# A fused norm, gated attention and expert-choice block: x^T loaded beside x, and the orders of the engines changed

### What is the reference?

```
xn = layernorm(x)                                  # per row of 128, eps 1e-5
q, k = rms_norm(xn Wq^T) * gain, rms_norm(xn Wk^T) # 8 heads of 128
v, g = xn Wv^T, sigmoid(xn Wg^T + bg)
scores = q k^T / sqrt(128), causal in chunks of 64; y_in = softmax(scores) v
y_cross: state = state * gamma + k^T v over the 4 chunks, gamma = exp(sum(log g) in the chunk)
attn = (y_in + y_cross) Wo^T
probs = softmax(xn gate_w)                         # 8 experts
g, m = top_k(probs^T, 64)                          # each expert picks 64 of the 256 rows
moe = scatter_add(g * (gelu(xn[m] w1) w2))         # cast to bf16
out = x + attn + moe
```

### What does the change do?

- The first load brings x^T with the small vectors; x itself is loaded behind the two halves of the first query weights.
- x^T is centred by a product with a constant matrix (1 - 1/128 on the diagonal, -1/128 elsewhere, made on GpSimd) where the centred x was turned; the two centring operations on VectorE and the tile xc fall away. The normalised rows (xn) on GpSimd are made by subtracting the mean and multiplying by rstd in one operation.
- The first query half of tile 0 runs ahead of the logits; the statistics come behind the copies of xT on VectorE.
- The log-gate sums (DEC) go into bank 5 instead of bank 7, behind the reading of the first keys in that bank, and later in TensorE's order.
- All five orders are new.

```diff
-            sp.dma_start(xs_in[:, :], xs).then_inc(load_x, 16)
+            sp.dma_start(xts_in[:, :], xts).then_inc(load_xt, 16)
...
             for half in range(2):
                 cols = slice(half * GW // 2, (half + 1) * GW // 2)
                 sp.dma_start(wqk_in[:, 0, cols], wq_T[:, cols]).then_inc(load_q0[half], 16)
+            sp.dma_start(x_in[:, :, :], x).then_inc(load_x, 16)
             sp.dma_start(wqk_in[:, 1, 0:GW], wk_T[:, 0:GW]).then_inc(load_qk[0][1], 16)
...
-        LG, DEC, PT_B = bank[2][:, 0:HT * (H + E)], bank[7][:, 0:2 * H], bank[0][0:E, 0:T]
+        LG, DEC, PT_B = bank[2][:, 0:HT * (H + E)], bank[5][:, 0:2 * H], bank[0][0:E, 0:T]
...
+            def centred(t):
+                return pe.matmul(XT_B[t], cent[:, :], xT_in[:, t * P:(t + 1) * P], start=True, stop=True)
...
-            pe.wait_ge(pool_step, pool_at["ident"])
-            pe.wait_ge(dve_step, dve_at["xc0"])
-            done("xT0", pe.transpose(XT_B[0], xc[:, 0, :], ident[:, :]))
-            pe.wait_ge(dve_step, dve_at["xc1"])
-            done("xT1", pe.transpose(XT_B[1], xc[:, 1, :], ident[:, :]))
+            pe.wait_ge(pool_step, pool_at["cent"])
+            pe.wait_ge(load_xt, 16)
+            done("xT0", centred(0))
+            done("xT1", centred(1))
+            pe.wait_ge(act_step, act_at["cxT0"])
+            pe.wait_ge(load_q0[0], 16)
+            done("p00qa", project_half(0, 0))
             pe.wait_ge(dve_step, dve_at["cxT1"])
-            pe.wait_ge(act_step, act_at["cxT0"])
             for t in range(HT):
                 mm = pe.matmul(LG[:, t * (H + E):(t + 1) * (H + E)], xT[:, t * P:(t + 1) * P], gates_w, start=True, stop=True)
             done("logits", mm)
-            pe.wait_ge(load_q0[0], 16)
+            pe.wait_ge(load_q0[1], 16)
+            done("p00q", project_half(0, 1))
             done("p01qa", project_half(1, 0))
-            pe.wait_ge(load_q0[1], 16)
             done("p01q", project_half(1, 1))
-            done("p00qa", project_half(0, 0))
-            done("p00q", project_half(0, 1))
             pe.wait_ge(dve_step, dve_at["wl0k"])
             done("p00k", project_split(0, 0, "k"))
```

The orders, cut to what the prediction speaks of (steps of the old list, then of the new one):

```diff
 pe_steps (second head group to the first turns)
-... "pT", "decayp", "N0", "p10q", "p10k", "p11k", "T00q", "p11q", "T01k", "N1", "V10", "T01q", "T00k", "V11", ...
+... "pT", "N0", "p10q", "p11q", "p11k", "p10k", "T00q", "T01q", "T01k", "decayp", "N1", "V10", "T00k", "V11", ...
 pe_steps (experts)
-... "W1", "gather", "O12", "gates", "up1", "up2", "up3", "up0", "dn1", "dn2", "dn0", "dn3", ...
+... "W1", "gather", "gates", "O12", "up0", "up1", "up3", "up2", "dn1", "dn3", "dn2", "dn0", ...
 act_steps
-... "s10q", "q10k", "c00q", "q11k", "s11q", ...
+... "s10q", "s11q", "q11k", "c00q", "q10k", "decaye", ...
 dve_steps (start)
-"heat", "st0", "st1", "mv0", "mv1", "xc0", "xc1", "cxT1", "lxT1", "lg", "gmax", "z", "gsh", ... "wl0k", "gsum", "ginv", "probs", ...
+"heat", "cxT1", "causalb", "lxT0", "lxT1", "slot", "st0", "st1", "mv0", "mv1", "s00q", "lg", "wl0k", "z", "gmax", ... "probs", ...
 dve_steps (end of the ranking)
-... "hot0", "hot1", "decay", "cw1", "max1", "picked", "gate1", "cw0", "inv1", "gate0", "cW1", ...
+... "hot1", "hot0", "cw1", "max1", "picked", "gate0", "gate1", "inv1", "cw0", "attn1", "cW1", ...
```

More of the change, by code:

```diff
@@ L17, in norm_attention_and_expert_choice_ffn_kernel @@
     nc: bass.Bass,
-    xs: bass.AP,
+    xts: bass.AP,
+    x: bass.AP,
     wq_T: bass.AP,
@@ L57, in bc @@
         return ap.broadcast_to(list(shape))
-    pe_steps = ["xT0", "xT1", "logits", "p01qa", "p01q", "p00qa", "p00q", "p00k", "p01k", "pT", "decayp", "N0",
[4 rows of a table removed]
-    act_steps = ["cxT0", "hxT1", "hxT0", "gexp", "zexp", "zln", "wh0k", "q01q", "wh1q", "q00q", "wh1k", "q00k",
[4 rows of a table removed]
-    dve_steps = ["heat", "st0", "st1", "mv0", "mv1", "xc0", "xc1", "cxT1", "lxT1", "lg", "gmax", "z", "gsh", "zn",
[7 rows of a table removed]
[L78 to L81, removed]
+    pe_steps = ["xT0", "xT1", "p00qa", "logits", "p00q", "p01qa", "p01q", "p00k", "p01k", "pT", "N0", "p10q", "p11q",
[4 rows of a table added]
+    act_steps = ["cxT0", "hxT0", "hxT1", "q00q", "wh0k", "q01q", "wh1q", "gexp", "wh1k", "q00k", "zexp", "q01k",
[4 rows of a table added]
+    dve_steps = ["heat", "cxT1", "causalb", "lxT0", "lxT1", "slot", "st0", "st1", "mv0", "mv1", "s00q", "lg", "wl0k",
[7 rows of a table added]
+    pool_steps = ["tie0", "cent0", "cent", "ident0", "slot_i", "causal0", "mhalf", "causal2", "causal1", "later0",
+                  "var", "rstd", "ev", "ident", "xn0", "wl1k", "whole0", "part0", "lp0", "ll1", "gain", "part1",
+                  "lp1", "ll2", "whole", "left1", "lp2", "later", "xn1", "part2", "xnh", "AZ0", "tie1", "identb",
+                  "left2", "tie2", "AZ1", "xnl", "part3"]
     pe_at, act_at, dve_at, pool_at = ({name: n + 1 for n, name in enumerate(steps)}
@@ L282, in tie_break @@
                                           pattern=[[1, T]], channel_multiplier=-1)
+            done("tie0", pool.memset(tie[:, :, :], 0.0))
+            done("cent0", pool.memset(cent[:, :], -1.0 / D))
+            done("cent", pool.affine_select(out=cent[:, :], in_=cent[:, :], compare_op=ALU.not_equal, fill=1.0 - 1.0 / D,
+                                            base=0, pattern=[[-1, P]], channel_multiplier=1))
             done("ident0", pool.memset(ident[:, :], 0.0))
+            done("slot_i", pool.iota(slot_i[:, :], pattern=[[1, K]], base=0, channel_multiplier=0))
@@ L291, in _ @@
+            done("rstd", pool.tensor_tensor(rstd[:, :], var[:, :], bc(mhalf[:, :], P, HT), ALU.pow))
+            done("ev", pool.tensor_scalar(ev[:, :], var[:, :], P * RMS_EPS, 0.0, ALU.mult, ALU.add))
             done("ident", pool.affine_select(out=ident[:, :], in_=ident[:, :], compare_op=ALU.not_equal, fill=1.0, base=0,
                                                          pattern=[[-1, P]], channel_multiplier=1))
-            pool.wait_ge(dve_step, dve_at["mv1"])
-            done("var", pool.tensor_scalar(var[:, :], mv[:, :, 1], LN_EPS, 0.0, ALU.add, ALU.add))
@@ L295, in _ @@
[L295 to L314, removed]
@@ L315, in _ @@
-            done("gain", pool.tensor_scalar(gain_c[:, :], gain_in, ROOT, 0.0, ALU.mult, ALU.add))
+            done("xn0", pool.tensor_scalar(xn[:, 0, :], x_in[:, 0, :], mv[:, 0, 0:1], rstd[:, 0:1], ALU.subtract, ALU.mult))
             pool.wait_ge(act_step, act_at["wh1k"])
@@ L318, in _ @@
                                                        wqk_hl[:, 1, 0, 1 * GW:2 * GW].bitcast(fp32), ALU.subtract))
-            done("tie1", tie_break(0))
[L320 to L323, removed]
@@ L324, in _ @@
-            done("part2", pool.tensor_copy(parts[:, :, :, 1], left[:, 0, :, :]))
+            done("whole0", pool.memset(whole[:, :], 0.0))
+            pool.wait_ge(dve_step, dve_at["probs"])
+            done("part0", pool.tensor_scalar(scaled[:, :, :], probs[:, :, :], 1.0 / HALF_ONE, 0.0, ALU.mult, ALU.add))
+            pool.wait_ge(dve_step, dve_at["logg"])
+            done("lp0", pool.tensor_copy(loggp[:, :, 0, :], logg[:, :, :]))
+            done("ll1", pool.tensor_tensor(logl[:, 0, :, :], logg[:, :, :], loggp[:, :, 0, :], ALU.subtract))
@@ new lines, in _ @@
+            done("gain", pool.tensor_scalar(gain_c[:, :], gain_in, ROOT, 0.0, ALU.mult, ALU.add))
+            done("part1", pool.tensor_copy(parts[:, :, :, 0], scaled[:, :, :]))
+            done("lp1", pool.tensor_copy(loggp[:, :, 1, :], logl[:, 0, :, :]))
+            done("ll2", pool.tensor_tensor(logl[:, 1, :, :], logl[:, 0, :, :], loggp[:, :, 1, :], ALU.subtract))
+            done("whole", pool.memset(whole[0:C, :], 1.0))
+            done("left1", pool.tensor_tensor(left[:, 0, :, :], scaled[:, :, :], parts[:, :, :, 0], ALU.subtract))
@@ new lines, in _ @@
+            done("lp2", pool.tensor_copy(loggp[:, :, 2, :], logl[:, 1, :, :]))
+            done("later", pool.memset(later[C:P, 0:C], 1.0))
+            done("xn1", pool.tensor_scalar(xn[:, 1, :], x_in[:, 1, :], mv[:, 1, 0:1], rstd[:, 1:2], ALU.subtract, ALU.mult))
+            done("part2", pool.tensor_copy(parts[:, :, :, 1], left[:, 0, :, :]))
+            done("xnh", pool.tensor_copy(xn_h[:, :, :], xn[:, :, :]))
+            done("AZ0", pool.memset(AT[C:P, 0, :, 0:2, 0:C], 0.0))
+            done("tie1", tie_break(0))
@@ L471, in _ @@
             done("pT", mm)
-            pe.wait_ge(pool_step, pool_at["lp2"])
+            pe.wait_ge(load_vo[0][1], 16)
+            pe.wait_ge(load_vo[0][0], 16)
+            done("N0", value_weights(0))
+            pe.wait_ge(dve_step, dve_at["wl1q"])
+            done("p10q", project_split(1, 0, "q"))
+            pe.wait_ge(act_step, act_at["cpT"])
+            done("p11q", project_split(1, 1, "q"))
+            pe.wait_ge(pool_step, pool_at["wl1k"])
+            pe.wait_ge(dve_step, dve_at["cN0"])
+            done("p11k", project_split(1, 1, "k"))
+            done("p10k", project_split(1, 0, "k"))
```

(151 more changed lines are left out.)

140 lines of the change are left out of this document (48 added, 92 removed), and 30 rows, old and new, of tables (act_steps, dve_steps, pe_steps).

### Where does the old version spend its time?

One profiled execution on the slowest core, in us unless ns is written; L12 is line 12 of the kernel. 1 busy time (PEld: TensorE's weight loads), 2 busy tenths in 40 slices (PEclk: granted clock), 3 DMA queues, 4 the chain that ended last, 5 costly groups with the idle time before them and its releaser, 6 DMA issues.

```text
span 49.4 us, 1307 instructions; the slowest of 8 cores (48.1 to 49.4 us)
## 1 busy us (share of the span) xinstructions
PE 42.0 (85%) x486; PEld 35.5 (72%) x486; DVE 34.8 (70%) x110; ACT 31.3 (63%) x102; POOL 12.6 (26%) x41
## 2 busy tenths in 40 slices
PE   0003699999999999999999999999999999999900
PEld 0002488776886795749968679987999999899900
DVE  0017458995599999999999999999671016593820
ACT  4600619876689599999799679903999684523000
POOL 4764879878877600000000000000000000000000
PEclk9999999999999999999999999999999999999999
DMA  0555999960000489799999999998200000000011
GB/s 0 115 100 105 259 338 284 345 237 32 0 7 0 96 103 166 139 398 408 292 219 342 288 315 345 315 371 358 106 23 13 0 0 0 0 0 13 0 53 53
DMA packets 3190, 7.71 MB, mean 156 GB/s; under 512 B 360, under 2 KB 1008, under 8 KB 3184
## 3 DMA queue, kind: packets, MB, share of 16 engines
q1 hardware_dynamic: 3184, 7.62, 52.4%
HBM read 7.48 MB, written 0.14 MB: 154 GB/s over the span
## 4 chain that ended last, share of the span: by engine, by line
PE 78%; DVE 9%; DMA 6%; ACT 1%; issue 1%
PE bank L397 11%; PE bank L431 8%; PE bank L355 8%; PE bank L339 7%; PE bank L438 7%; PE bank L360 7%; PE bank L344 7%; DMA xs_in<-xs 6%; PE bank L371 4%; PE bank L386 4%; PE bank L380 2%; PE bank L457 2%; PE bank L445 2%; PE bank L349 2%; PE bank L391 2%; PE bank L403 2%
## 5 line engine op out<-in xcount | busy, mean ns | idle before, releaser
L765 DVE SCALAR_TENSOR_TENSOR ahead<-probs_row,probs,tie 128x256 bf16<-128x256 f32 x16 | 6.8, 475 | 0.0
L344 PE MATMUL bank<-wqk_hl,xT_hl 128*128 128x512 f32 x18 | 6.4, 500 | 0.0
L397 PE MATMUL bank<-vS,AT 128*128 128x128 f32 x48 | 6.1, 277 | 0.0
L397 PEld LDWEIGHTS bank<-vS,AT 128*128 128x128 f32 x48 | 5.8, 192 | 0.2
L617 ACT ACTIVATE ex<-bank,neg_max 128x64 f32<-128x64 f32 x16 | 4.4, 365 | 2.3 <-DVE neg_max L770 2.3
L744 DVE TENSOR_TENSOR qk<-bank,rn 128x512 f32<-128x512 f32 x8 | 5.0, 681 | 0.0
L355 PEld LDWEIGHTS bank<-ident,qk 128*128 128x128 f32 x32 | 3.6, 140 | 1.8 <-DVE qk L744 1.0
L344 PEld LDWEIGHTS bank<-wqk_hl,xT_hl 128*128 128x128 f32 x18 | 4.1, 237 | 0.9
L740 DVE TENSOR_REDUCE ssq<-sq 128x4 f32<-128x512 f32 x6 | 4.0, 678 | 1.1 <-ACT sq L586 1.1
L355 PE MATMUL bank<-ident,qk 128*128 128x128 f32 x32 | 4.5, 277 | 0.1
L586 ACT ACTIVATE sq<-bank 128x512 f32<-128x512 f32 x6 | 3.6, 600 | 1.4 <-PE bank L344 0.8
(11 more groups left out here) (166 smaller groups left out, 90.4 us busy)
## 6 DMA issues: line engine op xcount, KB each, us to landing
w_in<-w SPq DMA_DIRECT2D x8, 512.0 KB, 12.7
probs_row<-probs_dram SPq DMA_DIRECT2D x2, 512.0 KB, 7.1
wqk_in<-wk_T SPq DMA_DIRECT2D x2, 256.0 KB, 5.4
wv_in<-wv SPq DMA_DIRECT2D x2, 256.0 KB, 6.8
wo_in<-wo_T SPq DMA_DIRECT2D x2, 256.0 KB, 7.1
wqk_in<-wq_T SPq DMA_DIRECT2D x2, 128.0 KB, 4.1
wqk_in<-wq_T SPq DMA_DIRECT2D x1, 256.0 KB, 5.6
xs_in<-xs SPq DMA_DIRECT2D x1, 140.5 KB, 2.7
```

Of the source, the lines that this page charges most:

```text
L344: mm = pe.matmul(PJ[g][t][w][:, :], xT_hl[:, a, rows], wqk_hl[:, wi, b, cols], start=(n == 0), stop=(n == 2))
L397: mm = pe.matmul(OB[dst], AT[:, g, h, blk, :], vS[:, src, g * G + h, :], start=(first and h == 0), stop=(last and h == G - 1))
L765: return dve.scalar_tensor_tensor(out=ahead[:, t, e, :], in0=probs_row[:, e, :], scalar=probs[:, t, e:e + 1], in1=tie[:, t, :], op0=ALU.su ...
```

### How long did it take before?

| | before |
|---|---|
| time, median of 3 runs | 51.15 us (50.95 to 51.27) |
| profiled execution: time | 51.52 us |
| its span, slowest core | 49.4 us (cores 48.1 to 49.4) |
| TensorE busy | 42.0 us (85%) |
| VectorE busy | 34.8 us (70%) |
| ScalarE busy | 31.3 us (63%) |
| GpSimd busy | 12.6 us (26%) |
| chain of waits by engine | PE 78%, DVE 9%, DMA 6%, ACT 1% |
| longest waits of TensorE | 4.5 us for xc (first tile), 0.4 us for xT |

### What happened to the run time?

Run time went up by 4.7%.

| | before | after |
|---|---|---|
| time, median (4 runs each) | 51.19 us | 53.62 us (53.36 to 54.42) |
| ratio after / before | | 1.0466, 95% interval 1.0393 to 1.054 |
| profiled execution: time | 51.52 us | 54.42 us |
| its span, slowest core | 49.4 us (cores 48.1 to 49.4) | 52.3 us (cores 48.8 to 52.3) |
| chain of waits, TensorE / VectorE / DMA | 78% / 9% / 6% | 37% / 36% / 15% |

A forecast was written before the change was run, and what follows sets the result against it. The prediction took TensorE as the bound (42.0 us busy in a 49.4 us span), so an earlier start would pay. Of 0.9 us won, 0.3 was to remain: 51.15 - 0.3 = 50.85 us, range 50.2 to 51.6.

The forecast's parts named there:

- The early start: First queries on TensorE: start about 4.4 us, three halves from 6.6 end at 9.3, 0.9 us earlier than 10.21.
- The bound: Whole kernel: TensorE's start time is what can be won, provided VectorE and ScalarE keep up; TensorE holds 78% of waits.
- The first keys: After the first queries: x lands near 7.0 us, wl0k ends near 9.8, keys start 0.4 us early, not 0.9.
- The stage to the first scaled queries: Behind the first keys: the copy of the turned keys, at 19.11 us before, comes at about the same time.
- One core's landings: Loads at the start: first half of query weights about 4.4 us, second taken at 6.6, x near 7.0.
- The experts: First expert product, 35.08 us before: waits for both gate sums, 0.3 us more; decay product gone, 0.17 us less.
- The rankings: VectorE runs its 16 rankings without pause up to the copy of the gathered rows, 34.11 to 34.80 us before.
- The other side: Late x delays rstd and probabilities, rankings 0.5 us late, experts 0.7 us late: 51.85 us; slower by over 1%: 0.15.

### Why was the prediction wrong?

The main cause: the early start was not followed by early keys. x, loaded behind the first query weights, landed at 6.4 us instead of 3.1, so VectorE made statistics, scaled logits (8.8 us instead of 6.5) and then the split of the first keys' weights, which the key products on TensorE need, one behind the other. The first key product started at 9.79 us instead of 9.60 at the median of the eight cores, and at 11.89 instead of 9.82 on the latest. TensorE stood idle ahead of the keys, and on some cores (three of eight in each of two profiles of the changed kernel, the slowest core among them in the second) it then stayed at half its rate into the products of the value weights. Three edits to the new orders (GpSimd's subtraction for the second keys told to wait until VectorE has made the probabilities, the gelu table load behind the first expert product, and the constant tables for the rankings made early on GpSimd) took the kernel from 4.7% to 4.0% above the one before, within the intervals, though the stage behind the first scaled queries was then back at 31.21 us (31.14 before the change, 32.14 with it). Keeping TensorE busy in the gap as well brought it from 4.0% to 2.2%, and freeing the split from x instead brought it to 1.9%; with the loads in the changed kernel's order these are the largest effects that an edit showed, about 0.9 and 1.1 us of the 2.43. Both together gave 2.4%, no more than either, which suggests that they remove the same loss.

Point by point:

- The early start. Forecast: the first queries run from 4.4 and end at 9.3 us. They ran from 4.35 to 9.06 at the median (6.12 to 9.82 before): this step held. (The "at most 5.3" us for the landing of the second half of the weights is misread: in that row 5.3 is the median of five loads, the longest took 5.6.)
- The bound. That TensorE sets the end was true before (78% of the chain) and stopped being true: after the change the chain was 37% TensorE, 36% VectorE. The forecast named VectorE as the limit of the gain, but did not let it become the bound for a loss.
- The first keys. Forecast: x near 7.0 us, split near 9.8, keys 0.4 us early. Measured at the median: x at 6.45, split at 9.73. The step that failed is the "0.4 us early": the keys started 0.2 us late at the median core, and 0.8 and 2.1 us late at the latest core of two profiles. The 0.4 was taken against 10.21, where the chain of waits of the slowest core passes from the queries to the keys; in the timeline of that core the first key product starts at 9.65, and over the eight cores at 9.60 (median).
- The stage to the first scaled queries. The forecast took its length as before, and so had the copy of the turned keys at about the same time; the copy started 0.8 to 1.2 us later at the median core. The stage, from the split of the first keys' weights on, took longer: the probabilities' product, 0.18 us before, took 1.05 to 1.24 us on six of eight cores because GpSimd's 1.27 us subtraction ran beside it. With that subtraction moved, the stage shrank from 6.50 to 5.42 us. With that edit alone the time hardly moved (4.4% above the kernel before, 4.7% without it), since on the slowest core the scaled queries waited for TensorE's value weights too.
- TensorE's rate. The forecast left the length of the products behind the first keys as it was. On single cores the key products took 0.43 us and the value weights 0.21, on others 0.23 and 0.11, and in the second profile of the changed kernel such a core set the time. Before the change the keys had taken 0.43 on some cores too, the value weights 0.11 on all eight. The granted clock reads 1.00 in both stretches; by their spacing the two are its two levels, 512 columns in 0.43 us being 1.2 GHz. On every core TensorE had begun the first queries at the lower level (0.43 us per product of 256 columns, twice the 0.21 of 128). Ahead of the slow products it had idled 0.4 to 2.8 us; on other cores it idled as long (0.4 to 1.1 us) and had the higher level by the value weights, so that the length of the gap alone does not tell the cores apart. With the gap filled by eight products of zeros the value weights ran at the higher level on all eight cores, and took 1.05 us instead of 1.91 on the slowest. The Trainium skill, "TensorE: Matmul & The Clock Gate", section "Wait — 56ns, not 53.3ns?", has 426.7 ns between products of 512 columns at the lower and 215.7 at the higher level; the trace agrees at the lower level with 0.43, and shows 0.23 at the higher one.
- One core's landings. The sum used the landings of one core. After the change x landed between 5.5 and 8.0 us on eight cores, and the time is the slowest core's plus 2.1 us. Before, the first keys stood behind 3.6 us of queries and started between 9.34 and 9.82 us on the eight cores, after the change between 9.25 and 11.89.
- The experts. Forecast: 0.3 us more for the gate sums, 0.17 less for the decay. The gate sums ended at 37.54 us and the experts started at 37.65, right behind the product ahead of them; the sums cost nothing. What cost 0.43 us was the table load ahead of the first gelu, which in the new order waits for the second expert product; told to wait for the first one, the stage took 12.54 us, as before the change. The forecast did not look at it.
- From the first to the second group's scaled queries VectorE took 5.25 us instead of 4.90, of which the forecast says nothing; no run took this apart.
- The rankings. GpSimd's list ended at 16.8 us before and at 23.8 after, so that its last subtraction ran beside VectorE's rankings: one of the 16 took 0.55 to 0.98 us instead of 0.48. With the constant tables made during GpSimd's wait for the statistics, GpSimd ended before the rankings, and the stretch from the second group's queries to the gathered rows took 13.48 us (13.91 with the change, 13.69 before).
- The other side. The forecast's scenario (late x, late probabilities, VectorE late at the rankings, 51.85 us) had the right direction and the right first step; it put VectorE 0.5 us late at the rankings, where it measured 1.1 to 1.5 at the median core, and had 0.2 us for the gate sums, where the table load cost 0.43.

What stays open: with orders mended and TensorE kept busy, 2.2% (1.1 us) remain. The traces point to the late x (logits at 9.5 us instead of 6.5, and the probabilities behind them at 11.8 instead of 9.8), but this is not shown, since no run took it away without moving the query weights: x loaded first made the kernel slower still (6.4% above the kernel before), since the second half of the query weights then landed 2.65 us later. Why single cores keep the lower level after the same gap is open too.

### What carries over to other kernels?

Starting the busiest engine earlier was worth nothing here, since its second input did not come earlier: follow each load that is moved back to the step that first needs it, and count what queues behind that step on the other engines. On eight cores, read the landings and the stage ends on all of them, since a wait that is short at the median can set the time on one. When orders are changed, look at what each long operation of GpSimd and each table load now runs beside.

### What did the runs show of the hardware?

- A VectorE product of 16 columns with two SBUF inputs took 1.05 to 1.24 us beside GpSimd's subtraction of 512 columns, and ended with it; reductions with one input ran beside the same subtraction in 0.67 to 0.69 us, as elsewhere. Where a VectorE subtraction with two SBUF inputs had started first, GpSimd's was the one that took longer: 1.80 and 1.66 us on two cores, 1.27 otherwise.
- After the same wait of 0.7 us for the split, TensorE on core 2 took 0.23 us per key product and on core 3 0.43, and then 0.21 us per product of the value weights, with a granted clock of 1.00 in the profile of both. With eight products of zeros in the gap the value weights took 0.11 us each on all eight cores (the first of them 0.21 on three).
- On the slowest core after the change the loads moved at 95 to 198 GB/s between 1.3 and 6.5 us, and at 287 and 403 GB/s between 9.1 and 11.8. 128 KB put ahead of the query weights made their halves land 2.6 us later, more than the 0.7 to 1.4 us that 128 KB take at those early rates (an estimate from them).
